# The last two of eight query blocks run as one interleaved piece

## What was changed

The eighth step is gone. Step 6 stops after block 7's queries, and one new piece, `finish`, does the rest of blocks 6 and 7 with an explicit order on each engine. Block 6's attention uses the output and accumulator banks; between its four output products stand block 7's scores, residual transposes and probability transposes. Block 7's attention is done in two halves of 256 queries, each followed by two output products. Block 7's residual goes to a buffer of its own (`r7`, the space of `xf`), with its own statistics. Tile 1 of block 7 keeps the exp by head; tiles 0, 2 and 3 have one exp for all heads. Block 6's normalisation and the scale and shift by gamma and beta go into the second half of the piece. The amount of matmul work stays the same. In the diff below, `max7`, `shift7`, `sums7`, `root7` and the like are the earlier helpers for block 7's buffers.

```diff
+        att6_ps = [*out_ps, *acc]
+        scores7_ps = [sc_banks, acc, sc_banks, acc]
+        HALF = BLOCK // 2
+        att7_ps = [[pair[c // 2][:, c % 2 * HALF:(c % 2 + 1) * HALF] for c in range(CHUNKS)] for pair in (sc_banks, acc)]
+        hT7_ps = [*hT_ps, *sc_banks]
+        out7_ps = [*out_ps, *sc_banks]
+        r7 = xf
...
+                    sp.wait_ge(y_step, Step(BLOCKS).at(-1, PART * (t + 1)))
+                sp.dma_start(out[Step(BLOCKS).rows(-1, t * P, P), :], r7[:, t, :]).then_inc(r_free[t], 16)
...
-                if c >= 2 and st.has_next:
+                if c >= 2 or st.last_but_one:
                     pe.wait_ge(q_lo, st.at(1, PART * (c + 1)))
+                banks = att6_ps if st.last_but_one else att_ps
...
             def output_bank_free(st, t):
                 if t >= 2:
-                    if not st.ends(0):
-                        pe.wait_ge(r_sum, st.at(0, PART * (t - 1)))
-                elif st.has_next:
+                    pe.wait_ge(r_sum, st.at(0, PART * (t - 1)))
+                elif st.last_but_one:
+                    pe.wait_ge(att_lo, st.at(0, PART * (t + 1)))
+                else:
                     pe.wait_ge(q_lo, st.at(1, PART * (t + 1)))
-                else:
...
+                if st.last_but_one:
+                    return
...
+            def finish(st):
+                def residual7_T(n, t):
+                    for k in ks:
+                        mm = pe.transpose(hT7_ps[t][:, k * P:(k + 1) * P], hf[st.parity(1)][:, k, t * P:(t + 1) * P], ident[:, :])
+                    mm.then_inc(hT7_done, 1)
+                def probs7_T(t):
+                    pe.wait_ge(p_norm, st.at(1, PART * (t + 1)))
+                    if t >= 1:
+                        pe.wait_ge(pT_lo, st.at(1, PART * t))
+                    else:
+                        pe.wait_ge(hT7_copied, 4)
+                    for j in range(PAIRS):
+                        mm = pe.transpose(pT_ps[:, j * P:(j + 1) * P], s[:, t % S_BUFS, j * P:(j + 1) * P], ident[:, :])
+                    mm.then_inc(pT_done, PART)
+                def attend7(half):
+                    pe.wait_ge(pT_lo, st.at(1, 2 * PART * (half + 1)))
+                    pe.wait_ge(v_in, 16 * 4 * (st.batch(1) + 1))
+                    cols = slice(half * HALF, (half + 1) * HALF)
+                    for c in range(CHUNKS):
+                        for a in range(2):
+                            mm = split_products(att7_ps[half][c], lambda l, k: v_bd[:, l, c, a, :],
+                                                lambda l, k: pT_s[:, l, 2 * c + a, cols], [0], a == 0, a == 1)
+                        mm.then_inc(av7, 1)
+                def output7(t):
+                    for k in ks:
+                        if t % 2 == 0:
+                            pe.wait_ge(att7_lo, CHUNKS * (t // 2) + k + 1)
+                        mm = split_products(out7_ps[t], lambda l, k: act_s[:, l, k, t * P:(t + 1) * P],
+                                            lambda l, k: wo_s[:, l, k, :], [k], k == 0, k == CHUNKS - 1)
+                    mm.then_inc(out_proj, PART)
+                attend(st, 0)
+                attend(st, 1)
+                pe.wait_ge(q_lo, st.at(1, PER_BLOCK))
+                pe.wait_ge(k_in, 16 * GROUP * (st.batch(1) + 1))
+                score_products(st, 1, 0, scores7_ps[0])
+                attend(st, 2)
+                attend(st, 3)
+                residual_T(st, 0)
+                residual_T(st, 1)
+                output(st, 0)
+                residual_T(st, 2)
+                residual_T(st, 3)
+                pe.wait_ge(shift_step, 2)
+                residual7_T(0, 2)
+                residual7_T(1, 3)
+                pe.wait_ge(att_lo, st.at(0, PER_BLOCK))
+                score_products(st, 1, 1, scores7_ps[1])
+                pe.wait_ge(hT_copied, st.at(0, PER_BLOCK))
+                residual7_T(2, 0)
+                residual7_T(3, 1)
+                output(st, 1)
+                probs7_T(0)
+                score_products(st, 1, 2, scores7_ps[2])
+                output(st, 2)
+                pe.wait_ge(exp_done, st.at(1, 2 * PART))
+                score_products(st, 1, 3, scores7_ps[3])
+                probs7_T(1)
+                output(st, 3)
+                pe.wait_ge(shift_step, 6)
+                attend7(0)
+                probs7_T(2)
+                pe.wait_ge(r_sum, st.at(0, 3 * PART))
+                output7(0)
+                probs7_T(3)
+                pe.wait_ge(r_sum, st.at(0, 4 * PART))
+                output7(1)
+                pe.wait_ge(shift_step, 8)
+                attend7(1)
+                output7(2)
+                output7(3)
...
+            def finish(st):
+                def exp7(t):
+                    act.wait_ge(shift_step, 2 * t + 2)
+                    act.activation(s[:, t % S_BUFS, :], s[:, t % S_BUFS, :], ACT.Exp, scale=SCALE).then_inc(exp_done, PART)
+                def exp7_by_head(t, part):
+                    act.wait_ge(shift_step, 2 * t + 2)
+                    per_bank = HEADS // 2
+                    for h in range(part * per_bank, (part + 1) * per_bank):
+                        col = h % per_bank * KEYS
+                        exps = act.activation(s[:, t % S_BUFS, h * KEYS:(h + 1) * KEYS], scores7_ps[t][part][:, col:col + KEYS],
+                                              ACT.Exp, scale=SCALE, bias=mx[:, t, h:h + 1], accum_out=den[:, t, h:h + 1])
+                    exps.then_inc(exp_done, PART // 2)
...
+                for c in range(CHUNKS):
+                    attended_hi(st, c)
+                exp7(0)
+                for t in range(TILES):
+                    residual(st, t)
+                for n, t in enumerate((2, 3, 0, 1)):
+                    residual7(n, t)
+                exp7_by_head(1, 0)
+                probs7_T_hi(0)
+                exp7_by_head(1, 1)
+                exp7(2)
+                probs7_T_hi(1)
+                exp7(3)
+                for c in range(CHUNKS):
+                    attended7_hi(0, c)
+                probs7_T_hi(2)
+                normalise(Step(BLOCKS - 1), -1, 0)
+                normalise(Step(BLOCKS - 1), -1, 1)
+                probs7_T_hi(3)
+                normalise(Step(BLOCKS - 1), -1, 2)
+                normalise(Step(BLOCKS - 1), -1, 3)
+                deviation(0)
+                for c in range(CHUNKS):
+                    attended7_hi(1, c)
+                for t in range(1, TILES):
+                    deviation(t)
...
+            def finish(st):
+                def attended7_lo(half):
+                    cols = slice(half * HALF, (half + 1) * HALF)
+                    for c in range(CHUNKS):
+                        dve.wait_ge(att7_hi, CHUNKS * half + c // 2 * 2 + 2)
+                        biased_lo(act_s[:, LO, c, cols], att7_ps[half][c], bias[:, 3, c:c + 1], act_s[:, HI, c, cols]).then_inc(att7_lo, 1)
+                def residual7_stats(t):
+                    dve.wait_ge(out_proj, st.at(1, PART * (t + 1)))
+                    dve.wait_ge(hT7_biased, t + 1)
+                    dve.tensor_tensor(r7[:, t, :], out7_ps[t], r7[:, t, :], ALU.add).then_inc(r_sum, PART)
+                    dve.wait_ge(r_sum, st.at(1, PART * (t + 1)))
+                    dve.bn_stats(stats7[:, t, :], r7[:, t, :]).then_inc(stats7_step, 1)
+                    dve.wait_ge(stats7_step, 2 * t + 1)
+                    dve.bn_aggr(mv7[:, t, :], stats7[:, t, :]).then_inc(stats7_step, 1)
+                    dve.wait_ge(stats7_step, 2 * t + 2)
+                    dve.tensor_scalar(var7[:, t:t + 1], mv7[:, t, 1:2], EPS, None, ALU.add).then_inc(var_made, 1)
...
+                def normalise7(t):
+                    root7(t)
+                    dve.tensor_scalar(r7[:, t, :], r7[:, t, :], mv7[:, t, 0:1], rstd7[:, t:t + 1], ALU.subtract,
+                                      ALU.mult).then_inc(ln_done, PART)
+                attended_lo(st, 0)
+                attended_lo(st, 1)
+                max7(0)
+                shift7(0)
+                attended_lo(st, 2)
+                attended_lo(st, 3)
+                sums7(0)
+                residual_stats(st, 0)
+                max7(1)
+                scaled7(1)
+                residual_stats(st, 1)
+                max7(2)
+                shift7(2)
+                probs7_T_lo(0)
+                summed7(1)
+                residual_stats(st, 2)
+                sums7(2)
+                max7(3)
+                shift7(3)
+                probs7_T_lo(1)
+                sums7(3)
+                residual_stats(st, 3)
+                attended7_lo(0)
+                probs7_T_lo(2)
+                residual7_stats(0)
+                probs7_T_lo(3)
+                residual7_stats(1)
+                dve.wait_ge(ln_done, st.at(0, PER_BLOCK))
+                normalise7(0)
+                attended7_lo(1)
+                normalise7(1)
+                residual7_stats(2)
+                normalise7(2)
```

(173 more changed lines are left out.)

180 lines of the change are left out of this document (70 added, 110 removed).

## What the kernel has to compute

```python
scores = einsum('bsd,btd->bst', x, ctx);  ti = softmax(scores) @ ctx
h = tanh(concat([x, ti]) @ trans_W + trans_b) + x
Q, K, V = heads(h @ Wq.T + bq), heads(ctx @ Wk.T + bk), heads(ctx @ Wv.T + bv)
o = softmax(Q @ K.T / sqrt(32)) @ V
y = h + merge(o) @ Wo.T + bo
out = (y - mean(y)) * rsqrt(var(y) + 1e-5) * gamma + beta
```

## The kernel as it stood

| | us |
|---|---|
| median of 3 runs | 502.51 (502.43 to 502.6) |
| the profiled execution's own time | 502.53 |
| its span | 500.7 |
| TensorE matmuls busy | 467.6 (93%) |
| VectorE busy | 341.4 (68%) |
| ScalarE busy | 243.2 (49%) |
| GpSimd busy | 278.2 (56%) |

### Its profile

How to read it: one execution, slowest core, us unless ns; L and a number is a source line. 1 busy time by engine, 2 the same in 40 slices (tenths; PEclk the granted TensorE clock), 3 DMA queues, 4 the chain that set the end, 5 groups by cost and what they waited for, 6 DMA issues and landing times.

```text
span 500.7 us, 7441 instructions
## 1 busy us (share of the span) xinstructions
PE 467.6 (93%) x2432; PEld 391.8 (78%) x2432; DVE 341.4 (68%) x491; ACT 243.2 (49%) x444; POOL 278.2 (56%) x256
## 2 busy tenths in 40 slices
PE   6989989899999999999999999999999999993890
PEld 6867878788887888788878888888878888882680
DVE  3974578659774878569854977477855976566267
ACT  5654345542466236733574346722673347388230
POOL 1412027643668555863769357855587276537754
PEclk9999989999999999999999999999999999997697
DMA  8999051200031202210031104010132000100202
GB/s 299 315 266 214 1 127 42 85 0 2 4 123 44 64 0 77 94 44 0 21 126 49 35 0 147 22 40 1 31 117 64 1 0 27 59 1 2 84 1 84
DMA packets 36253, 33.93 MB, mean 68 GB/s; under 512 B 22400, under 2 KB 22912, under 8 KB 36224
## 3 DMA queue, kind: packets, MB, share of 16 engines
q1 hardware_dynamic: 36224, 33.57, 22.2%
HBM read 20.98 MB, written 12.58 MB: 67 GB/s over the span
## 4 chain that ended last, share of the span: by engine, by line
PE 75%; DVE 11%; ACT 5%; DMA 4%; issue 3%; SPq 1%; ACTq 0%; DVEq 0%
PE out_ps L342 25%; PE acc L342 23%; PE sc_ps L342 14%; PE pT_ps L468 4%; PE pT_ps L490 3%; PE acc L378 2%; DVE pT_s L931 2%; DVE hf L837 2%; ACT pT_s L672 2%; DMA cw_b<-cw_scr 2%; DMA hf<-w 1%; PE acc L422 1%; PE acc L423 1%; DVE s L907 1%; DVE mx L886 1%
## 5 line engine op out<-in xcount | busy, mean ns | idle before, releaser
L1085 POOL TENSOR_TENSOR s<-s,rden 128x1024 f32<-128x1024 f32 x32 | 66.0, 2063 | 68.1 <-DVE rden L926 62.3
L342 PE MATMUL acc<-x_s,w_s 128*128 128x512 f32 x384 | 95.7, 399 | 0.4 <-ACT hf L629 0.4
L342 PE MATMUL out_ps<-wo_s,act_s 128*128 128x512 f32 x360 | 91.7, 401 | 0.0
L342 PEld LDWEIGHTS acc<-x_s,w_s 128*128 128x128 f32 x384 | 70.9, 190 | 15.3 <-ACT hf L629 0.8
L342 PEld LDWEIGHTS out_ps<-wo_s,act_s 128*128 128x128 f32 x360 | 65.5, 188 | 13.6
L1089 POOL TENSOR_TENSOR r<-r,bcast 128x512 f32<-128x512 f32 x32 | 42.2, 1329 | 60.2 <-ACT r L682 60.2
L931 DVE TENSOR_TENSOR pT_s<-pT_ps,pT_s 128x1024 fp32r<-128x1024 f32 x32 | 38.7, 1209 | 26.0 <-ACT pT_s L672 26.0
L657 ACT ACTIVATE s<-s 128x1024 f32<-128x1024 f32 x29 | 30.9, 1066 | 47.9 <-DVE s L907 47.9
L1112 POOL TENSOR_TENSOR r<-r,bcast 128x512 f32<-128x512 f32 x31 | 39.8, 1285 | 24.4 <-ACT r L686 20.8
L342 PEld LDWEIGHTS sc_ps<-k_bd,q_s 128*128 128x128 f32 x360 | 47.8, 193 | 3.9 <-DVE s L907 1.4
L342 PE MATMUL sc_ps<-k_bd,q_s 128*128 128x256 f32 x360 | 49.0, 286 | 1.0 <-DVE s L907 1.0
(11 more groups left out here) (140 smaller groups left out, 777.4 us busy)
## 6 DMA issues: line engine op xcount, KB each, us to landing
xf<-xT SPq DMA_DIRECT2D x8, 1024.0 KB, 5.5
out<-r SPq DMA_DIRECT2D x32, 256.0 KB, 2.0
cw_b<-cw_scr SPq DMA_DIRECT2D x8, 256.0 KB, 3.8
hf<-w SPq DMA_DIRECT2D x1, 1024.0 KB, 6.6
hf<-wkT SPq DMA_DIRECT2D x1, 1024.0 KB, 10.9
r<-w SPq DMA_DIRECT2D x1, 1024.0 KB, 12.4
s<-wqT SPq DMA_DIRECT2D x1, 1024.0 KB, 14.3
cw_scr<-v_bd SPq DMA_DIRECT2D x4, 256.0 KB, 3.7
```

The source lines that it names most:

```text
L342: mm = pe.matmul(out_ap, stat(a, k), mov(b, k), start=first and k == ks[0] and j == 0, stop=last and k == ks[-1] and j == 2)
L1085: pool.tensor_tensor(p, p, rden[:, t, :].unsqueeze(2).to_broadcast((P, HEADS, KEYS)), ALU.mult).then_inc(p_norm, PART)
```

## A guess before measuring

The prediction took TensorE to bound the kernel until block 7's softmax stands alone. From 502.5 us it subtracted 10 for waits and clock and 3 for the tail, giving 489.5 us, range 485.5 to 495.

## Timing with the edit

The edit saved 1.6% of the run time.

The kernel takes 494.47 us (median of 4 runs, 492.34 to 494.89) where the kernel before took 502.47 us beside it: a ratio of 0.9837, 95% interval 0.9802 to 0.9873, so 8.0 us less.

A forecast was written before the change was run, and what follows sets the result against it.

The forecast's parts named there:

- The main cause: Block 6's four output products, 2.9 us each, go into TensorE's waits for block 7's probabilities, 10.9 us idle before.
- the softmax chain of the last tiles: Block 7's last tiles: chain not shortened, now queued behind block 6's statistics on VectorE and its residual bias on GpSimd.
- The tail: After the last matmul: 9 us expected instead of 12.0, as two tiles are done earlier; gain 3 us.
- GpSimd's end: At the kernel's end, GpSimd's 14 gamma and beta passes of 1.27 us nearly tie, ending near the last tile.
- a gain of 10 us from waits and clock: Ahead of the last matmul: about 15 us of TensorE idle time and slower clock, less 5 us of remaining stalls.
- The four stalls: TensorE waits before the second probability transpose, first attention half, second half and its output: 5 us together, clock not lowered for long.
- its way to a loss: Block 6's normalisation on ScalarE waits for GpSimd's inverse root before the last probability copy: about 504 us; chance of slower 0.05.
- the old durations: The new order of blocks 6 and 7 was followed with operation times from before, leaving four TensorE stalls, 5 us together.

## Review

### Why the prediction was right in direction and 5 us too low

**The main cause, as predicted.** Before, TensorE waited 10.9 us in the last step for block 7's probabilities and ran at half its clock behind the waits (granted clock 0.50 from 460 to 470 us, 1.00 after the change). The change puts block 6's output products into those waits. With only block 6's third and fourth output products put back ahead of block 7's transposes, the stretch from block 6's attention to the last matmul took 62.57 us, as in the kernel before (62.68), against 56.95 us in the changed one, and TensorE's idle time was 10.80 us instead of 7.30.

**The halves matter more than the forecast said.** It counted what they bring in the tail alone. With the attention's halves both put ahead of block 7's four output products, that stretch took 59.21 us: 2.26 us of the 5.73 us gained there need the halves too, because their first two output products fill the wait for the last probabilities. Over the whole piece, taking away either one costs about the same, 5.63 us for block 6's products and 5.41 us for the halves, of 8.76 us; the two gains do not add.

**A step that stays open.** The forecast took the softmax chain of the last tiles as no shorter. For the last tile that holds, but the third tile's sixteen exps by head (4.84 us on ScalarE) became a subtraction, an exp and a sum of 1.29, 1.15 and 1.19 us. No run put this back alone, so its part in the gain is not shown.

**The tail, right in cause and size.** Forecast: 9 us instead of 12, as two tiles are finished earlier. Measured: 8.94 us instead of 11.97. With both halves ahead of the four output products, the tail was 12.09 us again.

**GpSimd's end, not a tie.** The forecast let gamma's and beta's passes on GpSimd end near the last tile. They end at 488.54 us, while VectorE's last operation ends at 490.58: GpSimd mattered through VectorE, not by its own end.

**The step that was mis-sized: a gain of 10 us from waits and clock.** Of 15 us of idle time and lost clock ahead of the last matmul the forecast left 5 us. 8.85 us were left, 7.30 us of idle time and 1.55 us of clock, and the gain ahead of the last matmul came to 5.73 us (0.4 us between the two sums is not assigned). The four stalls that it named (before the second probability transpose, the first attention half, the second half and its output product) were in the right places, but 5 us was forecast for them and 6.76 us was found, and 0.54 us in a fifth; and the clock was forecast to hold, but fell. The measured 494.47 us lies only half a microsecond inside the stated range of 485.5 to 495.

- 2.30 us of TensorE's time ahead of the second attention half: ScalarE's copy of the last probabilities stood behind two normalisations that waited for GpSimd's inverse root. With the copy put ahead, this wait vanished, but the end came only 1.04 us earlier, as the next wait grew to 3.88 us. The forecast named this hold as its way to a loss; it occurred, at 2.30 us.
- 2.75 us ahead of the third output product: VectorE's root and normalisation of the first tile, queued before the low part that the product needs, took 3.79 us. The forecast worked with the old durations: in the old trace root and normalisation of a tile took 1.63 to 2.13 us. With GpSimd's passes for block 6 cut to 8 columns they took 1.40 us, the wait was gone, and the piece was 3.24 us shorter. The old trace showed the same effect, but less of it: there one 128 x 1 operation of the root averaged 0.58 us where it took 0.16 us when free.
- 1.55 us of clock: the last two output products took 7.40 us instead of 5.85, in a stretch with a granted clock of 0.84 and TensorE busy for 6.35 of 10 us, behind the waits of 2.30 and 2.75 us. Without the second of these waits the loss only moved: the attention half behind the first took 4.60 us instead of 3.10.

The Trainium skill bears on the second point: "SBUF — State Buffer", section "Who interferes with whom", says that a VectorE instruction with two SBUF inputs contends with a GpSimd instruction that reads SBUF, and that the one issued second blocks until the other ends. The traces agree: the root's products with two SBUF inputs took 0.16 to 1.20 us, and each that took more than 0.2 us ended 0.01 to 0.02 us behind a pass of GpSimd, while the reciprocal with one input took 0.15 to 0.17 us throughout. The same section says that `tensor_scalar` can enter two-port modes when its operands meet their conditions, and that these contend as well; the normalisation, of that form, took 0.55 us free and 1.37 to 1.40 us beside a pass.

The Trainium skill's "TensorE: Matmul & The Clock Gate", section "What's actually happening", has the clock at 1.2 or 2.4 GHz, set by how busy TensorE has been. The traces agree in the two levels: transposes behind waits of 4.14 and 2.61 us took 1.97 and 1.94 us, and 1.03 to 1.09 us where output products stood between. The wait just ahead does not decide it alone: with both halves ahead of the output products, transposes behind a wait of 2.58 us took 1.06 us.

### What to carry to other kernels

Where the last block's dependent chain leaves the bounding engine idle, keep independent products of the block before for those gaps: two products of 2.9 us each, in the right places, were worth 5.6 us here, as they also kept the clock up. Cutting the last block in halves took 3.15 us off the tail and 2.26 us ahead of it, but it brings another engine's closing work ahead of operations that the bounding engine still needs; order the queue by who waits. Find out what two such steps are worth by taking away each from the whole: here each cost over 5 us of 8.76. A schedule made from old durations must price VectorE operations as held when it puts GpSimd's passes beside them.

### What the runs showed of the hardware

A VectorE product of 128 x 1 took up to 1.20 us, longer than VectorE's normalisation of 128 x 512 when free (0.55 us), because a GpSimd pass of 1.27 us ran beside it: with those passes cut to 8 columns it took 0.16 us. Waits of TensorE of 2.29 and 2.75 us were each followed by matmuls that took about 1.5 us longer, one of 2.30 us was not: what a wait costs behind it was not read from its length alone. And TensorE's work ahead of the change, in the same order in all kernels, ended up to 2.8 us apart in the traces (424.4 to 427.2 us), which is more than the 1.04 us that moving one copy on ScalarE was worth: only a stretch counted from a common point tells such runs apart.
